# The norm joined to the preparation of a state scan, and the scan with more buffers between its engines

**Profiler page.** One profiled execution on the slowest core, in us unless ns is written; L12 is line 12 of the kernel. 1 busy time (PEld: TensorE's weight loads), 2 busy tenths in 40 slices (PEclk: granted clock), 3 DMA queues, 4 the chain that ended last, 5 costly groups with the idle time before them and its releaser, 6 DMA issues. The chain is left out here.

```text
span 966.0 us, 14022 instructions
## 1 busy us (share of the span) xinstructions
PE 631.7 (65%) x4104; PEld 405.9 (42%) x4105; DVE 633.9 (66%) x1290; ACT 382.9 (40%) x740; POOL 282.1 (29%) x271
## 2 busy tenths in 40 slices
PE   6826544656677571199997068888450089999990
PEld 6711112323344251066665035555340056666660
DVE  7641316878798578777776667676579945555554
ACT  6110438655554152522222342444470633333332
POOL 0035005876866200234442240000102013333320
PEclk9955555998989665599999567899855589999996
DMA  9000006000000261111120633320363001111105
GB/s 340 13 12 7 0 0 240 6 0 1 0 1 0 101 233 49 28 44 59 55 54 31 143 80 84 107 91 2 129 222 139 30 21 43 43 40 38 38 17 133
DMA packets 39592, 64.62 MB, mean 67 GB/s; under 512 B 15220, under 2 KB 32356, under 8 KB 37364
## 3 DMA queue, kind: packets, MB, share of 16 engines
q1 hardware_dynamic: 31892, 46.48, 15.1%
q0 software_dynamic: 5376, 12.85, 4.4%
q10 hardware_dynamic: 2272, 4.63, 1.5%
HBM read 52.44 MB, written 11.21 MB: 66 GB/s over the span
## 5 line engine op out<-in xcount | busy, mean ns | idle before, releaser
L1477 POOL DMA_INDIRECT y_rows<-e_y,slot_row x56 | 55.3, 987 | 175.3 <-DVE e_y L1592 175.3
L1562 ACT ACTIVATE e_mh<-e_mt 128x384 f16<-128x384 f32 x112 | 49.0, 488 | 120.3 <-PE e_mt L1533 120.3
L691 POOL TENSOR_TENSOR gated_input<-gate,input_gain 128x656 f32<-128x656 f32 x48 | 75.7, 1577 | 66.5 <-ACT gate L664 66.5
L1512 PE MATMUL e_y_ps<-wt,e_mh 128*128 x336 | 86.9, 326 | 3.1 <-DVE e_ml L1623 1.6
L1513 PE MATMUL e_y_ps<-wt,e_ml 128*128 x336 | 82.4, 246 | 0.0
L726 DVE TENSOR_TENSOR_SCAN state<-decay,driven_ps 128x656 f32<-128x656 f32 x48 | 73.0, 1520 | 12.2 <-POOL read_state L704 8.5
L2187 DVE TENSOR_REDUCE at_peak<-at_banks 82x2 f32<-82x456 f32 x96 | 57.8, 626 | 22.8 <-PE at_banks L1941 21.7
L1606 DVE SCALAR_TENSOR_TENSOR e_m<-e_up,e_sg 128x384 f32<-128x384 f32 x56 | 31.2, 558 | 61.6 <-ACT e_sg L1557 61.6
L794 PE MATMUL y_ps<-read_state,ident 128*128 128x328 f32 x192 | 66.9, 474 | 5.5 <-POOL read_state L704 5.4
L1472 POOL DMA_INDIRECT xg<-x_rows,slot_token x48 | 46.6, 970 | 60.6 <-PE e_xt_ps L1486 47.2
L1495 PE MATMUL e_up<-wt,e_xh 128*128 x168 | 55.9, 333 | 3.6 <-issue 3.0
(11 more groups left out here) (357 smaller groups left out, 1629.5 us busy)
## 6 DMA issues: line engine op xcount, KB each, us to landing
spare<-in_packed SPq DMA_DIRECT2D x4, 1728.0 KB, 7.6
wt<-in_packed SPq DMA_DIRECT2D x4, 1728.0 KB, 14.0
spare<-in_packed SPq DMA_DIRECT2D x4, 1152.0 KB, 9.3
wt<-in_packed SPq DMA_DIRECT2D x4, 1152.0 KB, 11.5
patchT<-in_patches SPq DMA_DIRECT2D x6, 720.0 KB, 9.6
spare<-y_rows SPq DMA_DIRECT2D x16, 240.0 KB
b_up<-in_L_ffn_b SPq DMA_DIRECT2D x1, 3072.0 KB, 11.2
tok_w_raw<-in_L_tok_w ACTq DMA_DIRECT2D x6, 480.0 KB, 10.0
```

What stands on the lines that cost most here:

```text
L691: nc.gpsimd.tensor_tensor(W[:, j], R[:, j % 2], G[:, unit_cols(u)], ALU.mult).then_inc(gated, 1)
L1477: nc.gpsimd.indirect_dma_start(y_rows, bass.IndirectOffsetOnAxis(ap=slot_row[:, n:n + 1].bitcast(U32), axis=0), y[:, n % YBUF, :], None).t ...
L1512: nc.tensor.matmul(y_ps[:, 0:2 * D], mh[:, s, c * P:(c + 1) * P], w, start=c == 0, stop=False)
```

**Timings so far.**

| | before |
|---|---|
| median of 3 runs | 973.2 us (965.67 to 975.34) |
| profiled execution, its time | 967.74 us |
| its span in the trace | 966.0 us |
| TensorE matmul busy | 631.7 us (65%) |
| VectorE busy | 633.9 us (66%) |
| ScalarE busy | 382.9 us (40%) |
| GpSimd busy | 282.1 us (29%) |
| mean granted TensorE clock | 0.798 |

**Computes.**

```python
h = h + _L0_attn_ref(_layernorm(h), ...)

def _L0_attn_ref(x, A_log, D_param, W_bc, W_dt, W_dtp, b_dt, rms_scale):   # N = 16 states, R = 48
    A = -jnp.exp(A_log)
    bc = x @ W_bc
    B_sel, C_sel = (bc[..., :n], bc[..., n:])
    delta = jax.nn.softplus(x @ W_dt @ W_dtp + b_dt)
    delta = delta * lax.rsqrt(jnp.mean(delta * delta, axis=-1, keepdims=True) + 1e-06) * rms_scale
    delta = _soft_clamp(delta, 0.0001, 10.0)
    dE = delta[..., None]
    half = 0.5 * dE * A
    denom = 1.0 - half
    A_bar = (1.0 + half) / denom
    B_bar = jnp.sqrt(dE) * B_sel[:, :, None, :] / denom
    x_in = 0.5 * (x + x_prev)
    Bx = B_bar * x_in[..., None]
    _, all_h = lax.associative_scan(op, (A_bar, Bx), axis=1)
    y = jnp.sum(C_sel[:, :, None, :] * all_h, axis=-1)
    return y + D_param * x
```

**Patch.**

`normalize` is no longer called: its work stands in the preparation block, whose loads are issued at that block's start. The weights of delta's low rank and of B and C lie side by side in one tile, so that one pair of matmuls per piece of 328 columns gives both; the three bfloat16 parts of B and C are cut on VectorE from one copy of 32 rows. The work after it goes by pieces or units in place of whole tiles, the positive part of softplus is taken on VectorE, and the sum of squares adds the 64-channel part on VectorE ahead of 4 matmuls, where there were 8.

In the scan, odd states alternate between two state tiles, and the read products have four tiles in place of two. The last sums of a unit are taken in during the first steps of the next, and VectorE keeps a unit's output after step 3 of the next. The turning back stands in the scan's own block and uses six PSUM banks.

```diff
-        bc3_m = sb("w_bc3_main", [P, 3 * NBC])
-        bc3_t = sb("w_bc3_tail", [P, 3 * NBC])
-        dt_m = sb("w_dt_main", [P, DT_RANK])
-        dt_t = sb("w_dt_tail", [P, DT_RANK])
+        wc_m = sb("w_dt_bc_main", [P, DT + NBC])
+        wc_t = sb("w_dt_bc_tail", [P, DT + NBC])
...
-        H = sb("state", [P, 2, UCOLS])
-        CH = sb("read_state", [P, 2, UCOLS])
+        H = sb("state", [P, 3, UCOLS])
+        CH = sb("read_state", [P, 4, UCOLS])
         CS = sb("c_kept", [P, UCOLS])
         flat = lambda t: t[:].rearrange("p a c -> p (a c)")
-        rest = flat(W)[0:3 * NBC, 0:MAINC]
-        low = flat(W)[0:3 * NBC, MAINC:MAINC + MAINC // 2].bitcast(BF16)
-        dtT = flat(CH)[0:DT_RANK, :]
+        spread_rows = slice(DT, DT + NBC)
+        rest = flat(W)[spread_rows, 0:MAINC]
+        low = flat(W)[spread_rows, MAINC:MAINC + MAINC // 2].bitcast(BF16)
+        mixed_sb = flat(CH)[0:DT + NBC, 0:MAINC]
...
+                for w, cols in ((w_dt, slice(0, DT_RANK)), (w_bc, spread_rows)):
+                    sp.dma_start(wc_m[:, cols], w[0:DM, :]).then_inc(w_loaded, 16)
+                    for half in (lower, upper):
+                        sp.dma_start(wc_t[half, cols], w[DM:D, :]).then_inc(w_loaded, 16)
+                sp.dma_start(dtp[:], w_dtp).then_inc(dtp_loaded, 16)
+                for half in (lower, upper):
                     for i, v in enumerate(dt_vecs):
-                        sp.dma_start(vecs[half, 1, i:i + 1], v[DM:D].unsqueeze(1)).then_inc(loaded, 16)
-                    sp.dma_start(al[half, 1, :], a_log[DM:D, :]).then_inc(loaded, 16)
-                sp.dma_start(bc3_m[:].rearrange("p (a n) -> p a n", a=3),
-                             w_bc[0:DM, :].unsqueeze(1).broadcast_to([DM, 3, NBC])).then_inc(loaded, 16)
-                sp.dma_start(dt_m[:], w_dt[0:DM, :]).then_inc(loaded, 16)
-                sp.dma_start(dtp[:], w_dtp).then_inc(loaded, 16)
-                for i, v in enumerate(dt_vecs):
-                    sp.dma_start(vecs[:, 0, i:i + 1], v[0:DM].unsqueeze(1)).then_inc(loaded, 16)
-                sp.dma_start(al[:, 0, :], a_log[0:DM, :]).then_inc(loaded, 16)
-            LOADS = 16 * (2 * 6 + 7)
+                        sp.dma_start(vecs[half, 1, i:i + 1], v[DM:D].unsqueeze(1)).then_inc(v_loaded, 16)
...
+                def mix(g):
+                    rows, cols = tail_piece[g]
+                    pe.wait_ge(x_kept, 4 * (g + 1))
+                    o = pm[0:DT + NBC, g, 0:PIECE]
+                    nc.tensor.matmul(o, wc_m[:], xd[:, piece[g]], start=True, stop=False)
+                    nc.tensor.matmul(o, wc_t[rows, :], xd[rows, cols], start=False, stop=True).then_inc(mixed, 1)
+
+                def delta(g):
+                    rows, cols = tail_piece[g]
+                    pe.wait_ge(mix_kept, g + 1)
+                    low_rank = mixed_sb[0:DT_RANK, piece[g]]
+                    nc.tensor.matmul(pm[:, g, 0:PIECE], dtp[:, 0:DM], low_rank,
+                                     start=True, stop=True).then_inc(delta_main, 1)
+                    nc.tensor.matmul(pt[rows, g % 2, 0:PIECE], dtp[:, DM:D], low_rank,
+                                     start=True, stop=True, skip_group_check=True).then_inc(delta_tail, 1)
+
+                for b in range(4):
+                    turn(b)
+                pe.wait_ge(w_loaded, W_LOADS)
+                pe.wait_ge(consts, 6)
+                mix(0)
+                turn(4)
+                turn(5)
+                mix(1)
+                turn(6)
+                turn(7)
+                pe.wait_ge(dtp_loaded, 16)
+                delta(0)
+                mix(2)
+                delta(1)
+                mix(3)
+                delta(2)
+                delta(3)
+
+                for half in range(2):
+                    pe.wait_ge(squares, half + 1)
+                    for g in (2 * half, 2 * half + 1):
+                        last = nc.tensor.matmul(pm[:, g, 0:PIECE], ones[:], t2[:, piece[g]], start=True, stop=True)
+                    last.then_inc(rms_summed, 1)
...
+                for b in range(4):
+                    keep_turned(b)
+                keep_mix(0)
+                keep_turned(4)
+                keep_turned(5)
+                keep_mix(1)
+                keep_turned(6)
+                keep_turned(7)
+                act.wait_ge(v_loaded, V_LOADS)
+                abs_main(0)
+                keep_mix(2)
+                abs_main(1)
+                abs_tail(0)
+                keep_mix(3)
+                exp_of(0, 2)
+                abs_main(2)
+                abs_main(3)
+                abs_tail(1)
+                exp_of(1, 5)
+                exp_of(2, 6)
+                for u, n in ((0, 1), (2, 3), (1, 3)):
+                    act.wait_ge(exp_ready, n)
+                    nc.scalar.activation(t1[:, unit[u]], t1[:, unit[u]], ACT.Ln, bias=1.0).then_inc(softplus, 1)
+
+                act.wait_ge(small_set, 2)
+                for u in range(2):
+                    act.wait_ge(rms_summed, u + 1)
+                    nc.scalar.activation(rms[:, unit[u]].rearrange("p (g c) -> p g c", g=2),
+                                         pm[:, 2 * u:2 * u + 2, 0:PIECE], ACT.Ln,
+                                         scale=1.0 / D, bias=clamp_eps[:, 0:1]).then_inc(act_seq, 1)
+                for u in range(2):
+                    act.wait_ge(act_seq, u + 1)
+                    nc.scalar.activation(rms[:, unit[u]], rms[:, unit[u]], ACT.Exp, scale=-0.5).then_inc(rms_ready, 1)
+
+                for u, n in ((0, 1), (1, 3), (2, 4)):
+                    act.wait_ge(scaled, n)
+                    nc.scalar.activation(t1[:, unit[u]], t1[:, unit[u]], ACT.Tanh, scale=1.0 / REACH,
+                                         bias=clamp_b[:, 0:1]).then_inc(act_seq, 1)
+                link = chained(act, act_seq, 5)
+                act.wait_ge(act_seq, 5)
                 link(nc.scalar.activation(ln_d[:], t1[:], ACT.Ln, scale=REACH, bias=center_b[:, 0:1]))
-                nc.scalar.activation(t2[:], ln_d[:], ACT.Exp, scale=0.5).then_inc(gain, 1)
+                for u in range(UNITS):
+                    nc.scalar.activation(t2[:, unit[u]], ln_d[:, unit[u]], ACT.Exp, scale=0.5).then_inc(gain, 1)
...
+                def relu_main(g):
+                    dve.wait_ge(absolute, (1, 2, 4, 5)[g])
+                    nc.vector.tensor_scalar(ln_d[:, piece[g]], pm[:, g, 0:PIECE], vecs[:, 0, 0:1], 0.0,
+                                            ALU.add, ALU.max).then_inc(positive, 1)
+
+                def relu_tail(w):
+                    rows = (lower, upper)[w]
+                    dve.wait_ge(absolute, 3 * w + 3)
+                    nc.vector.tensor_scalar(ln_d[rows, MAINC:ALL].rearrange("p (g c) -> p g c", g=2),
+                                            pt[rows, :, 0:PIECE], vecs[rows, 1, 0:1], 0.0,
+                                            ALU.add, ALU.max).then_inc(positive, 1)
+
+                def split_bc(w):
+                    cols = unit[w]
+                    dve.wait_ge(mix_kept, 2 * w + 2)
+                    link = chained(dve, parts_seq, 6 * w)
+                    v, hi = mixed_sb[spread_rows, cols], parts[2 * NBC:3 * NBC, cols]
+                    link(nc.vector.tensor_copy(hi, v))
+                    link(nc.vector.tensor_tensor(rest[:, cols], v, hi, ALU.subtract))
+                    link(nc.vector.tensor_copy(low[:, cols], rest[:, cols]))
+                    nc.vector.tensor_copy(parts[NBC:2 * NBC, cols], low[:, cols]).then_inc(parts_seq, 1)
+                    nc.vector.tensor_tensor(rest[:, cols], rest[:, cols], low[:, cols],
+                                            ALU.subtract).then_inc(parts_seq, 1)
+                    dve.wait_ge(parts_seq, 6 * w + 5)
...
+                relu_main(0)
+                dve.wait_ge(x_kept, 2 * BATCH)
                 nc.vector.tensor_tensor(rows(G[:])[:, :, 1:SEQ], rows(xd[:])[:, :, 1:SEQ],
                                         rows(xd[:])[:, :, 0:SEQ - 1], ALU.add).then_inc(pre_dve, 1)
-                pre(nc.vector.tensor_copy(rows(G[:])[:, :, 0:1], rows(xd[:])[:, :, 0:1]))
-                dve.wait_ge(pre_dve, 3)
-                dve.wait_ge(softplus, 1)
-                dve.wait_ge(act_seq, 5)
-                pre = chained(dve, pre_dve, 3)
-                pre(nc.vector.tensor_tensor(t1[:], t1[:], ln_d[:], ALU.add))
-                nc.vector.tensor_tensor(t2[:], t1[:], t1[:], ALU.mult).then_inc(squares, 1)
-
-                dve.wait_ge(act_seq, 7)
-                nc.vector.scalar_tensor_tensor(out=t1[:, 0:MAINC], in0=t1[:, 0:MAINC], scalar=vecs[:, 0, 1:2],
-                                               in1=rms[:], op0=ALU.mult, op1=ALU.mult).then_inc(pre_dve, 1)
-                for half, c in ((slice(0, DT), 0), (slice(DT, P), UCOLS)):
+                nc.vector.tensor_copy(rows(G[:])[:, :, 0:1], rows(xd[:])[:, :, 0:1]).then_inc(pre_dve, 1)
+                relu_main(1)
+                relu_tail(0)
```

(203 more changed lines are left out.)

134 lines of the change are left out of this document (60 added, 74 removed).

**Predicted.** Handovers between engines, not one full engine, were taken to bound both stretches, with VectorE's own work the scan's floor. Savings of 38 + 10 + 5 + 1 = 54 us took 973.2 to 919, stated as 920 us, range 908 to 933.

**Outcome.** Run time went down by 4.2%.

The changed kernel took 930.0 us (median of 4 runs, 928.0 to 938.6) against 974.3 us (965.7 to 975.7) for the kernel before: a ratio of 0.958, with a 95% interval of 0.950 to 0.966. The median lies inside the predicted range, near its upper end; by the ratio, 0.958 of 974.3, it would be 933.4 us, just above the range. The sum behind it did not hold: 54 us were forecast, about 44 came by the medians and 37.6 by the spans of the profiled executions, and one of its two large terms was half missing. (The profiled execution of the kernel before lies 6.5 us under its median and that of the changed kernel 0.5 us above its own, which accounts for the difference between 44 and 37.6.)

A forecast was written before the change was run, and what follows sets the result against it.

The forecast's parts named there:

- The preparation, "38 us": Norm and preparation: earlier loads, joined low-rank products, fewer sum-of-squares matmuls and overlapped elementwise steps together save 38 us.
- about 14 us go: Preparation: loads issued under the norm remove the first product's 14.4 us wait after the barrier, about 14 us.
- 10 for the joined products: Preparation: separate low-rank products, at 91.6 to 101.8 us, are folded into those of B and C, saving 10 us.
- 14 for the rest: Preparation: sum of squares in 4 matmuls for 8, and elementwise steps overlapping by units, together save 14 us.
- VectorE's idle time at the unit ends, "10 us": Scan: of 13.9 us idle before the three unit outputs, the last, about 4 us, stays; 10 us go.
- The waits for GpSimd's read products, "perhaps 5 of 8.5 us": Scan: the recurrence's 8.5 us of waits shrink by perhaps 5 us, as the read products get a second tile.
- The barrier ahead of the third block, which turned the result back, "about 1 us": Behind the scan: without the third block's barrier about 1 us goes.
- The way to a slower kernel, that denser TensorE work here would cost the experts clock: Experts: matmuls at 393 ns, not 333, add 83 us, about 1002 us total; slower by over 1%: chance 0.02.

**Why the prediction's sum was wrong, though the median lies in its range.**

**Main cause of the outcome.** The kernel became about 44 us faster, 974.3 to 930.0 us. In the profiled executions, whose spans differ by 37.6 us, 19.5 us came from norm and preparation and 16.9 us from the scan. In the preparation the gain lies in the steps behind the first product, which now go by pieces and units, with the low-rank products joined to those of B and C: 75.8 us became 56.0 us (how this divides among those steps no run shows). In the scan VectorE's waits went: 10.0 us ahead of two unit outputs and 6.9 us ahead of the recurrences. The prediction had 54 us, 16.4 more than the spans gave. What is missing was lost in the preparation: VectorE's 16 normalizing instructions took 21.8 us where they had taken 4.7, because GpSimd now builds the selector (the matrix that spreads the rows of B and C) beside them, by a fill and three selects, and some of them are held, that is, do not end before GpSimd's instruction does. With the selector built only after the norm the kernel took 917.4 us and its first product started at 64.1 us in place of 80.6; with the selector left in place and the tiles normalized by a scalar_tensor_tensor it took 913.5 us, 16.5 us less than the changed kernel (17.4 us by the spans, 928.4 and 911.0). In the kernel before, a single GpSimd fill put beside the norm made 11.3 us of 4.7.

**The preparation, "38 us": wrong, it measured 19.5.** The failed step is the first, that with the loads issued under the norm "about 14 us go", which needs the first product to start 14 us earlier. The wait for the loads went, yet the first product started at 80.6 us, where it had been at 80.9: 0.3 us came of the 14. Where nothing holds the norm the term comes in full: with the selector built after it the first product starts at 64.1 us, and with the scalar_tensor_tensor at 64.4. The prediction took the normalizing for 4.7 us, a duration measured while GpSimd was idle, and never asked what GpSimd's 19 us of selector work, which also stood behind the barrier, would run beside once the barrier was gone. The other 24 us of this term, 10 for the joined products and 14 for the rest, came as 19.8. In the kernel with the other form of instruction, where nothing holds the norm, the first recurrence starts at 121.6 us instead of 156.7: 35 us, against the 38 forecast.

This is a rule that the Trainium skill states. Its page "SBUF — State Buffer", section "Who interferes with whom", says that a VectorE instruction in a two-port mode and a GpSimd instruction take turns at a shared pair of ports, that "the other **fully blocks**", and that two SBUF inputs on VectorE meet only GpSimd instructions that read SBUF. The traces here agree: a tensor_scalar lasted 6949 ns beside a fill of 6920 ns, a form with two SBUF inputs stayed at 408 ns beside that fill, and a sum of two SBUF tensors beside a select took 4.50 us in place of 2.19. Its page "VectorE: DVE Perf Modes", section "Mode 2×_2P — use both read ports for one tensor", names tensor_scalar and tensor_copy from SBUF as the instructions that run so; here it was a tensor_scalar, a copy and a cast that were held so by GpSimd.

**VectorE's idle time at the unit ends, "10 us": right.** The wait ahead of the first two of the three unit outputs fell from 10.0 us to none, and the last output's wait stayed, at 4.5 us where about 4 were forecast.

**The waits for GpSimd's read products, "perhaps 5 of 8.5 us": too small, and by its words put down to the wrong tile.** The recurrence's waits for GpSimd's read product fell from 8.5 us to none. The prediction gave as the reason that "those get a second tile", which says the read products. With these tiles kept, and only a single state tile for the odd states again, the waits came back to 7.6 us, the time from the first recurrence to the last grew from 140.7 to 146.5 us, and the kernel took 934.9 us. So the second tile for the odd states is what is needed. With the whole scan of before behind the new preparation the kernel took 948.0 us, so the new scan is worth 18 us by the times, 16.0 of them between the first recurrence and the last (156.7 to 140.7); the prediction had 15, and 1 for the block behind it.

**The barrier ahead of the third block, which turned the result back, "about 1 us": nearly nothing.** From the last recurrence to the next stage the time fell by 0.2 us. The turning back began sooner behind the output, but the last output waited 4.5 us, where it had waited 3.9: after the last recurrence TensorE now adds 16 matmuls of sums in a row, 4.68 us.

**The way to a slower kernel, that denser TensorE work here would cost the experts clock: it did not come.** The experts' matmuls took 333 ns before and after, and all that follows the scan took 635.4 and 635.0 us.

**The time.** 920 us was forecast with 908 to 933 around it, and the median is 930.0. That it lies in the range is luck: the range was wide enough for one lost term, the loss was not foreseen, and the scan gave a little more than forecast. The kernel in which nothing holds the norm, with the scalar_tensor_tensor, is nearest to what the forecast described, though some small steps behind the norm are still held in it: it took 913.5 us beside 970.3 for the kernel before, 57 us less (55.0 by the spans, 911.0 and 966.0), where 54 were forecast.

**What to carry to other kernels.**

When a barrier goes, list what every engine had behind it, and ask what each of those instructions will now run beside; a duration read while GpSimd was idle need not hold while it works. For work of GpSimd that can stand anywhere, choose a stretch in which VectorE is idle or reads from PSUM, or give VectorE a form that is not held: the form slower by 36 ns an instruction was worth 16 us here, beside a fill. A buffer handed between a full engine and a slower one wants a second tile on the side where the full engine waits: here that was the state tile, and second product tiles without it left 7.6 us of waits.

**What the runs showed that was not expected.**

- One GpSimd instruction can hold a VectorE instruction for its whole length: 6949 ns instead of 370 beside a fill of 6920 ns, 3.80 us instead of 0.17 for a copy of 12 columns beside a select.
- The hold works in both directions: with VectorE's sum of two SBUF tensors in its way, a select took 5.59 us, where the one before it took 3.83.
- A held instruction counts as busy. VectorE's busy time rose from 633.9 to 657.4 us, 17.1 of it in the held instructions, while the kernel became faster, and no wait for GpSimd's selector work is shown. The median beside the maximum in the view of one tile is where it shows.
- In the scan, where GpSimd works beside VectorE too, the recurrences were not held: with one input in PSUM they took 1520 ns and 1521 ns a piece, before and after, in a stretch with 76 us of GpSimd's products of gate and input.
